# A two-layer graph network on one core: residual loaded by tile, row numbers read early, last group ahead of the node tiles

### Which function is being tuned?

```python
h = relu(layernorm(x))
x = x + L0(h, node_vec1, src, dst, edge_attr_4, edge_attr_12)
h = relu(layernorm(x))
x = x + L1(h, src, dst, edge_attr_64, edge_attr_4)

# L0, in short (L1 has the same form, with w = edge_query @ tp_weight and one more product)
s0, s1 = linear(h) * z                   # skip, W_sc0 and W_sc1
h0, h1 = linear(h) * z                   # the row of the table, W_l1_0 and W_l1_1
w = silu(edge_features @ W_fc1 / sqrt(12)) @ W_fc2 / sqrt(100)
e0, e1 = h0[src], h1[src]                # gather, one row per edge
m = products of w, (e0, e1) and the 4 edge attributes
ns, nv = segment_sum(m, dst) / sqrt(8)
out = sin(pi/8) * (s0, s1) + cos(pi/8) * linear(ns, nv) * z
```

### Which lines change?

The node phase: the vector weights of layer 0 are loaded on ScalarE's queue, the scalar ones on the sync queue; TensorE runs 24 products of the identity before its first tile; `z1` is loaded on the sync queue inside the phase; VectorE copies the row numbers of the first four steps before the phase ends. The main phase: ScalarE no longer loads `z1` and all of `X1`, nor zeroes the tail of `acc[1]` (the windowed path leaves the tail out); `X1` is loaded a tile per quad by the sync queue, and `acc[1]` is zeroed a tile per quad from the first quad on. At the end of each layer the last step (the one of the last quad) goes ahead of node tiles on TensorE, ScalarE and VectorE, its store ahead of the loads of the last two tiles on the sync queue, and the first rows of its windows are read into registers beforehand.

```diff
+WARM = 24
...
+        def load_scalar_weights(eng, n, w_in):
+            a0, b0 = node_and_output_weights(n)[0:2]
             eng.dma_start(ra[n][:, 0:S0], a0).then_inc(w_in, 16)
             eng.dma_start(ra[n][:, S0:2 * S0], b0).then_inc(w_in, 16)
+        def load_vector_weights(eng, n, w_in):
+            a1, b1 = node_and_output_weights(n)[2:4]
             for c in range(3):
...
                 def sync_setup(sp):
-                    sp.wait_ge(zeroed, 1)
-                    load_node_weights(sp, 0, w_in[0])
+                    load_scalar_weights(sp, 0, w_in[0])
+
+                def scalar_setup(act):
+                    act.wait_ge(zeroed, 1)
+                    load_vector_weights(act, 0, w_in[0])
...
                 def tensor_setup(pe):
                     pe.wait_ge(consts, 7)
+                    keep_clock(WARM)
                     pe.wait_ge(zeroed, 8)
...
                 def vector_end(dve):
...
+                    dve.wait_ge(big_in, 80)
+                    for j in range(QUAD):
+                        dve.tensor_copy(idx[:, j, :], src_sb[:, j * CHUNKS:(j + 1) * CHUNKS]).then_inc(first_idx, 1)
                     dve.tensor_scalar(flag[:, :], worst1[:, :], 0.0, None, ALU.is_le)
...
-                    rolled(sp, NBATCH // 2, batches, tail=2)
+                    batches(0)
+                    sp.wait_ge(zf_out, 16)
+                    sp.dma_start(z1[:, :], z_flat[0:NTILE * TR].rearrange("(t p) -> p t", p=TR)).then_inc(z1_in, 16)
+                    with sp.Fori(1, NBATCH // 2) as i:
+                        batches(i)
...
+                            def load_x1(t):
+                                wait_for(sp, x1_in, 16 * t)
+                                sp.dma_start(x1_tile(t), xs[tile_rows(t), :]).then_inc(x1_in, 16)
...
+                                if n == 0 and within(i + 2 - LAG, 0, NTILE):
+                                    load_x1(i + 2 - LAG)
                                 if within(i - LAG - 1, 0, NTILE):
                                     store_tile(i - LAG - 1)
...
@@ sync queue, layer end @@
                             def drain():
                                 last = NTILE - 1
+                                if n == 0:
+                                    load_x1(last)
+                                starts = [first_row(NQUAD - 2, j) for j in range(QUAD)] + [first_row(NQUAD - 1, j) for j in range(LAST)]
                                 windows_stored(last - 2)
                                 load_sums(last - 2)
+                                store_tile(last - 3)
                                 for j in range(QUAD):
-                                    store_sums(NQUAD - 2, j)
-                                store_tile(last - 3)
+                                    store_sums(NQUAD - 2, j, starts[j])
+                                for j in range(LAST):
+                                    store_sums(NQUAD - 1, j, starts[QUAD + j])
                                 windows_stored(last - 1)
                                 load_sums(last - 1)
-                                for j in range(LAST):
-                                    store_sums(NQUAD - 1, j)
                                 windows_stored(last)
                                 load_sums(last)
...
-                                waits_alone(pool, e.idx_done, g + 1, 1)
+                                if n == 0 and isinstance(g, int) and g < QUAD:
+                                    pool.wait_ge(first_idx, g + 1)
+                                else:
+                                    waits_alone(pool, e.idx_done, g + 1 - (QUAD if n == 0 else 0), 1)
...
@@ TensorE, layer end @@
                                 output(NQUAD - 2)
                                 if n == 0:
-                                    for u in (t - 3, t - 2):
-                                        tile(u, last)
-                                    pe.wait_ge(n_row, t - 1)
+                                    tile(t - 3, last)
+                                    pe.wait_ge(n_row, t - 2)
                                 aggregate(NQUAD - 1, 0)
                                 transposes(last, last % 2, NQUAD - 1)
                                 output(NQUAD - 1)
+                                if n == 0:
+                                    for u in (t - 2, t - 1):
+                                        tile(u, NSUP)
                                 then()
                                 if n == 0:
-                                    for u in (t - 1, t):
-                                        tile(u, NSUP)
+                                    tile(t, NSUP)
...
-                                    if n == 0 and j == 3 and within(i - LAG - 1, 0, NTILE):
-                                        zero_next(i - LAG - 1)
+                                    if n == 0 and j == 3:
+                                        zero_next(i)
...
@@ ScalarE, layer end @@
-                                    node_norm(t - 2)
-                                    node_transposed_out(t - 2)
-                                    node_row(t - 2)
                                 pack(last, last % 2)
                                 transposed(NQUAD - 1, 0)
                                 window_sums(NQUAD - 1)
                                 if n == 0:
-                                    for u in range(t - 3, t + 1):
-                                        zero_next(u)
...
+                                    for u in range(t - 2, t + 1):
+                                        node_norm(u)
+                                        node_transposed_out(u)
+                                        node_row(u)
...
-                        act.dma_start(z1[:, :], z_flat[0:TAIL0].rearrange("(t p) -> p t", p=TR)).then_inc(z1_in, 16)
-                        act.dma_start(X1[:, :].rearrange("p (t f) -> p t f", f=F), xs[0:TAIL0, :].rearrange("(t p) f -> p t f", p=TR)).then_inc(x1_in, 16)
-                        for h in range(2):
-                            rest = (ROWS - TAIL0) // 3
-                            act.dma_start(acc[1][h, TAIL0:ROWS, :].rearrange("(p k) f -> p k f", k=3),
-                                          zero[0:rest, :].unsqueeze(1).broadcast_to([rest, 3, F])).then_inc(sums_zero1, 16)
...
@@ VectorE, layer end @@
                                     node_skip(t - 4)
-                                    node_scales(t - 2)
                                     multiply(NQUAD - 1, 0)
                                     then_indices()
                                     node_skip(t - 3)
+                                    node_scales(t - 2)
+                                    node_scales(t - 1)
                                     node_skip(t - 2)
-                                    node_scales(t - 1)
+                                    then_first()
                                     node_scales(t)
-                                    then_first()
                                     node_skip(t - 1)
                                     node_skip(t)
                                 else:
-                                    add_half(t - 2, 0)
-                                    add_half(t - 2, 1)
                                     multiply(NQUAD - 1, 0)
+                                    for u in range(t - 2, t + 1):
+                                        for h in range(2):
+                                            add_half(u, h)
...
-                        dve.wait_ge(z1_in, 16)
                         with dve.If(is_windowed(dve)):
-                            layers[0][0]()
                             layers[0][1]()
-                            dve.wait_ge(x1_in, 16)
```

More of the change, by code:

```diff
@@ L146, in gnn_kernel @@
         z_sb = sb("z_sb", [P, NT])
+        z1 = sb("z1", [TR, NTILE])
         ident = sb("ident", [P, P])
@@ L216, in gnn_kernel @@
         zf_out = sem("zf_out")
+        z1_in = sem("z1_in")
+        first_idx = sem("first_idx")
         def keep_clock(count):
@@ L229, in gnn_kernel @@
         NODE_LOADS, OUTPUT_LOADS = 8, 7
-        def load_node_weights(eng, n, w_in):
-            a0, b0, a1, b1, _, _ = node_and_output_weights(n)
+        def load_scalar_weights(eng, n, w_in):
+            a0, b0 = node_and_output_weights(n)[0:2]
             eng.dma_start(ra[n][:, 0:S0], a0).then_inc(w_in, 16)
             eng.dma_start(ra[n][:, S0:2 * S0], b0).then_inc(w_in, 16)
+        def load_vector_weights(eng, n, w_in):
+            a1, b1 = node_and_output_weights(n)[2:4]
             for c in range(3):
@@ L342, in sync_next @@
                     sp.wait_ge(zeroed, 7)
-                    load_node_weights(sp, 1, w_in[1])
+                    load_scalar_weights(sp, 1, w_in[1])
+                    load_vector_weights(sp, 1, w_in[1])
                     load_output_weights(sp, 1, u_in[1])
@@ L470, in first_phase @@
```

(29 more changed lines are left out.)

### Where does the old version spend its time?

The page is one execution under the profiler, slowest core; times in us unless marked ns, Lnnn a source line. Parts: engine busy times, 40 slices in busy tenths (PEclk is TensorE's granted clock), DMA queues, the critical chain, the costliest instruction groups (busy, mean ns, idle before and its releaser), DMA issues.

```text
span 2390.1 us, 76057 instructions
## 1 busy us (share of the span) xinstructions
PE 2080.9 (87%) x20252; PEld 1492.0 (62%) x20252; DVE 1522.1 (64%) x5133; ACT 1263.0 (53%) x6585; POOL 1659.0 (69%) x1719
## 2 busy tenths in 40 slices
PE   6956888888888888888886999999999999999997
PEld 5745666666666666666664666666666666666665
DVE  4324776677777777777674666666666666666664
ACT  3414455555555555555552555555555555555554
POOL 3124777777777777777772777777777777777773
PEclk9988999999999999999996999999999999999998
DMA  7463444444444444444442344444444444444442
GB/s 175 160 155 87 116 121 124 113 121 124 123 124 124 124 120 121 122 121 121 117 120 60 97 109 104 106 103 106 108 108 107 108 107 105 104 104 106 108 106 71
DMA packets 268830, 272.26 MB, mean 114 GB/s; under 512 B 88529, under 2 KB 230986, under 8 KB 268656
## 3 DMA queue, kind: packets, MB, share of 16 engines
q0 software_dynamic: 82976, 147.77, 25.4%
q1 hardware_dynamic: 159268, 111.55, 16.5%
q10 hardware_dynamic: 26539, 12.40, 2.0%
HBM read 219.47 MB, written 52.05 MB: 114 GB/s over the span
## 4 chain that ended last, share of the span: by engine, by line
PE 80%; issue 10%; ACTq 1%; DMA 1%; ACT 0%; DVE 0%; SPq 0%; POOL 0%; POOLq 0%; DVEq 0%
PE aps L804 28%; PE wps L784 15%; PE wps L782 11%; PE tps L824 8%; PE tps L1094 6%; PE hps L777 3%; PE tps L825 2%; PE tps L1096 2%; PE aps L1120 1%; PE tps L1098 1%; ACTq L1374 1%; PE aps L1119 1%; DMA split_d<-rad_p 0%; PE aps L1110 0%; DMA accin<-acc 0%
## 5 line engine op out<-in xcount | busy, mean ns | idle before, releaser
L1017 POOL DMA_INDIRECT G<-table,idx x1662 | 1622.0, 976 | 594.2 <-issue 457.0
L804 PE MATMUL aps<-Pr,S 128*32 128x160 f32 (+1 forms) x13296 | 712.3, 337 | 133.1 <-issue 125.5
L804 PEld LDWEIGHTS aps<-Pr,S 128*32 128x32 f32 x13296 | 445.5, 110 | 319.1 <-issue 256.7
L791 DVE TENSOR_TENSOR Pr<-wps,G 128x288 f32<-128x288 f32 x1385 | 550.1, 446 | 0.0
L793 DVE TENSOR_TENSOR Pr<-wps,G 128x384 f32<-128x384 f32 x554 | 306.2, 553 | 374.0 <-PE wps L784 237.4
L784 PE MATMUL wps<-tp_sb,query 64*128 64x224 f32 x1662 | 391.3, 369 | 0.0
L1233 ACT ACTIVATE agg_sb<-aps 128x64 f32<-128x64 f32 x554 | 121.9, 220 | 430.9 <-PE aps L804 427.1
L1401 DVE TENSOR_TENSOR S<-eq,meta_sb 128x384 f32<-128x384 f32 x554 | 307.4, 555 | 41.9 <-PE aps L804 31.8
L784 PEld LDWEIGHTS wps<-tp_sb,query 64*128 64x128 f32 x1662 | 291.5, 188 | 62.4 <-issue 46.2
L809 ACT ACTIVATE agg_sb<-aps 32x32 f32<-32x32 f32 x1662 | 312.9, 188 | 19.4
L782 PE MATMUL wps<-fc_sb,hid 100*128 100x192 f32 x1662 | 319.6, 328 | 0.0
(11 more groups left out here) (138 smaller groups left out, 1790.8 us busy)
## 6 DMA issues: line engine op xcount, KB each, us to landing
query<-query_t SPq DMA_DIRECT2D x139, 192.0 KB
G<-table,idx POOLq DMA_INDIRECT x1662
rad<-split_d SPq DMA_DIRECT2D x417, 54.0 KB
accin<-acc SPq DMA_DIRECT2D x138, 113.8 KB
acc<-sums SPq DMA_DIRECT2D x554, 20.0 KB
acc<-zero POOLq DMA_DIRECT2D x20, 400.0 KB, 3.6
acc<-zero ACTq DMA_DIRECT2D x69, 113.8 KB
split_d<-rad_p SPq DMA_DIRECT2D x70, 108.0 KB
```

The costliest lines, as they stand in the source:

```text
L791: return dve.tensor_tensor(out_p[:, :, col:col + 3 * V1].rearrange("p c (d v) -> p c d v", d=3), w[:, :, w_col:w_col + V1].unsqueeze(2).br ...
L804: return nc.tensor.matmul(out_ap, s_ap, p_ap[:, cols], start=start, stop=stop, tile_position=tile)
L1017: pool.indirect_dma_start(out=G[:, j, c, :], out_offset=None, in_=table[n][:, :], in_offset=bass.IndirectOffsetOnAxis(ap=idx[:, j, c:c + 1 ...
```

### What were the times without the change?

| what | value |
|---|---|
| time, median of 3 runs | 2408.53 us (2405.12 to 2410.95) |
| the profiled execution: its time | 2391.7 us |
| the profiled execution: span | 2390.1 us |
| TensorE busy, mean granted clock | 2080.9 us (87%), 0.971 |
| VectorE busy | 1522.1 us (64%) |
| ScalarE busy | 1263.0 us (53%) |
| GpSimd busy | 1659.0 us (69%) |

### What happened to the run time?

The edit cost 3.8% of the run time.

The changed kernel took 2507.08 us (median of 4 runs, 2481.63 to 2519.36) against 2409.74 us before: ratio 1.0375 with a 95% interval of 1.0272 to 1.0479. It is slower, where a gain of 30 us was forecast.

What follows compares the result with a forecast made beforehand. GpSimd's gathers were taken as the bound, so gaps between them were counted: 29 us from the head and 1 us from earlier node weights, layer ends nothing, giving 2408.5 - 30 = 2378 us, range 2369 to 2389.

Steps and rivals of the forecast that it cites:

- The head: Start of layer 0: without zeroing and z transfer ahead, the thirteenth gather comes about 174 instead of 202.80, 29 us gained.
- The node phase: Before layer 0's gathers: two queues load the node weights sooner, so TensorE starts earlier; guessed at 1 us.
- the first gather: Head of layer 0: expected near 154.5 us instead of 160.35, its row numbers no longer behind the z transfer.
- The first split: ScalarE's split of radial features, head of layer 0: expected near 156.5 us instead of 185.53, once its load lands.
- the only pace of layer 0: GpSimd bounds the kernel: gathers and issue about 2,080 of 2,390 us; other engines cost only where they hold up gathers.
- strongest way to the other side: Layer 0: one more sync-queue load per group, if that queue paced, costs 0.6 us in 69 groups, 41 us; slower 0.03.
- The warming: Before the node phase: 24 products on TensorE fill time it would wait anyway; no separate gain given.
- The new layer end: End of both layers: last aggregation 3 to 4 us earlier, but later sums loads and node tiles follow; counted as nothing.

### Why was the prediction wrong?

**The head came out right, in part by luck.** The prediction said that the thirteenth gather would come at about 174 us instead of 202.8, since ScalarE no longer issues the zeroing and the residual's load before it splits the radial features. It came at 174.7 us: 28 us, and they stand in every variant of the changed kernel. The way there was less so. The node phase was to end 1 us earlier: TensorE does start 3 us sooner, but ScalarE waits 17.3 us instead of 6.2 for the first store of the table, the phase ends about 5 us later, and the first gather comes at 159.3 us, not at the forecast 154.5. The first split comes at 160.4 us instead of the forecast 156.5, and from there to the thirteenth gather it takes 14.3 us instead of the 17.3 carried over from before, so two misses cancel. Why the table's first store lands later was not tried by itself.

**The step that failed: the sync queue's new load in each quad (four steps of edges) got no term in the sum, because GpSimd's gathers were taken as the only pace of layer 0.** In the kernel before this looks right: from the thirteenth to the last gather of layer 0 the gathers were held up for only 5.7 of 1051.6 us. But a second loop ran just at their pace and had no slack: from one quad's sums over four stores, two transfers of the split and the store of the table's row on the sync queue, to the load of the node tile's sums, VectorE's add and the next product, TensorE's aggregation, and the next sums. One pass of it took 15.31 us, twelve gathers 15.35 us, and VectorE waited for the sums in all 26 quads between 500 and 900 us. That GpSimd showed hardly any idle time was read as "it alone sets the pace", though it looks the same where a second loop is as long. In the changed kernel the gathers are held up for 143.7 us in layer 0, and that is the loss.

**The main cause of the loss is TensorE's clock in layer 0, which fell because the residual's load stands ahead of the load of the sums in the sync queue.** The load (about 0.4 us of issue) makes TensorE's wait for the second step's product of each quad 1.94 instead of 1.27 us (medians at the full clock); within or right behind such waits the granted clock goes to its lower level, 423 us of layer 0 against 38 before, and a step takes 4.38 instead of 3.86 us. Three runs hold it: with only this load moved behind the load of the sums, the kernel took 2360.5 instead of 2507.1 us; the kernel before, with only such a transfer added whose data nobody reads, took 2572.5 us against 2399.5; and the changed kernel with six products in TensorE's wait, whose result nobody reads, kept the full clock and took 2392.3 us.

The Trainium skill describes this in "TensorE: Matmul & The Clock Gate", section "HAM oscillation — how this bites in real kernels": where each pass of a loop waits for data between bursts of products, the clock drops again and again and its price is paid on every pass instead of once. The trace agrees in kind, with 32 falls in 69 quads, about one in two. It does not agree in size: the waits of that section's example are some 3 to 5 us, and here waits of 1.74 to 2.81 us stand at all 32 falls.

**The size.** The prediction's strongest way to the other side was this queue, at 0.6 us in 69 groups, 41 us, with a chance of 3%; no row was given for the 0.6 us. The mechanism was there, and the queue's own price was near: with the clock held at the full level by six filling products per quad, the kernel took 2392.3 us, and with the load moved as well 2354.5, so its place in the queue costs 38 us at the full clock, 23 of them seen in layer 0 of the profiled runs. What was missing is the clock: 2507.1 - 2392.3 = 115 us, and layer 0 of the profiled runs gives the same 115.5 (1195.2 against 1079.7). So of the 143.6 us that layer 0 lost against before, 115.5 are the clock, and 28.1 are the queue and somewhat longer gathers; the head's 28 us are set off by the latter alone. The wait of TensorE was treated as free because TensorE was not the bottleneck; but at the low clock VectorE waits for TensorE's weights (74.3 us between 500 and 900 us, before 32.7), and GpSimd for VectorE's row numbers (65.2 us, before 10.7).

**What else was tried.** The warming is not the cause: without it the changed kernel took 2506.3 us. The new layer end was forecast as nothing, and with the old one put back the kernel took 2365.9 against 2360.5 us, within the spread of either; the gap between the layers was not shortened by it (34.1 us with the old end, 35.1 with the new). In the kernel before, putting the load of the sums ahead of the store of the table's row was worth 34 us by the medians (2373.4 against 2407.4), of which only 10 us are seen in layer 0 of the profiled runs: the gathers are then held up no more.

**What beats both kernels.** The change with the load of the sums ahead of the store of the table's row, and the residual's load behind both: 2342.65 us, 0.9762 of before [0.9718, 0.9806]. Filling products on top of it gave 2349.3 us, no gain.

Three things stay open. Why the clock, once low, stayed there for some 13 us in the changed kernel and only some 4 us in the kernel before was not taken apart. Why the gathers of layer 0 take about 0.99 us instead of 0.974 in several kernels that load the residual by tile, 11 to 17 us in the layer, was not tried. And of the 34 us that the kernel before gains by the load of the sums alone, 17 lie between the profiled runs; the rest lies in runs of before that are slower than the profiled one and have a lower granted clock.

### What carries over to other kernels?

Before calling an engine the one bottleneck, follow one pass of the loop from a hand-over to the same hand-over a pass later. If the engines wait at each hand-over of that chain, it has no slack, though the busiest engine shows no idle time either, and an entry put into its queue costs time on every pass. Place a new transfer in an in-order queue behind what the next engine waits for, not where it is convenient: the same 57 KB, 69 times, cost 147 us more ahead of the load of the sums than behind it. And price a growing wait of TensorE with the low clock as well: here 0.5 to 0.7 us more per pass cost 23 to 38 us as a wait and 115 us through the clock.

### What did the runs show of the hardware?

With a wait of TensorE of 1.94 us per quad instead of 1.27 (medians at the full clock), nine falls of the clock of 4.2 us became 32 of 13.2 us, and six products of the identity in that wait took the time at the lower level from 423 to 7 us.

The granted clock reads 1.00 where the trace has no record yet. The stretch from 20 to 60 us reads 1.00 in the kernel before and 0.50 in the changed one, and a pair of the node phase's products takes 0.79 us in both (timelines: of before, then of after, near 20 us and at 13 us):

```profile
19.21 0.79 PE L657 MATMUL wps<-ra,hT 64*128 64x128 f32 x2
```

```profile
13.33 0.49 PE L677 MATMUL wps<-ra,hT 64*128 64x128 f32 x2
...
19.97 0.79 PE L677 MATMUL wps<-ra,hT 64*128 64x128 f32 x2
```

In the changed kernel the pair took 0.49 us at 13.33 us, where the granted clock reads 1.00, and 0.79 us where it reads 0.50. So this stretch ran at the lower level (1.2 GHz) in both kernels, and the 1.00 of before is no measurement. For the same reason the means over a whole execution (0.971 before, 0.874 after) can't be compared; those of layer 0 can.
